# Scores placed inside and behind a two-bank mixing, and transposes moved to another bank

**Profile.** How to read it: one execution, slowest core, us unless ns; L and a number is a source line. 1 busy time by engine, 2 the same in 40 slices (tenths; PEclk the granted TensorE clock), 3 DMA queues, 4 the chain that set the end, 5 groups by cost and what they waited for, 6 DMA issues and landing times.

```text
span 53.2 us, 1903 instructions
## 1 busy us (share of the span) xinstructions
PE 47.6 (89%) x717; PEld 39.5 (74%) x717; DVE 39.6 (74%) x175; ACT 28.2 (53%) x111; POOL 40.0 (75%) x70
## 2 busy tenths in 40 slices
PE   2999999999999999999999999999999997699200
PEld 2969986575868958849778849987899996699000
DVE  2988999958999999999930399280499932999800
ACT  0290531584398459996767975759903659000000
POOL 5845878487688899998999998808990995999300
PEclk9999999999999999999999999999999999999999
DMA  0489939940000000000000000006000606072894
GB/s 0 129 269 338 285 108 273 313 123 1 6 12 0 0 0 0 0 18 0 6 0 0 12 0 0 0 0 189 20 0 12 196 1 197 0 209 70 254 345 119
DMA packets 9251, 4.67 MB, mean 88 GB/s; under 512 B 517, under 2 KB 9242, under 8 KB 9242
## 3 DMA queue, kind: packets, MB, share of 16 engines
q1 hardware_dynamic: 8532, 4.20, 26.7%
q10 hardware_dynamic: 710, 0.34, 2.2%
HBM read 2.44 MB, written 2.10 MB: 85 GB/s over the span
## 4 chain that ended last, share of the span: by engine, by line
PE 88%; DVE 2%; ACT 1%; DVEq 1%; issue 1%; POOL 0%; POOLq 0%
PE tz_ps L791 13%; PE o_ps L901 13%; PE y_ps L908 11%; PE tz_ps L776 7%; PE s_ps L799 7%; PE s_ps L864 6%; PE sx_ps L851 4%; PE o_ps L765 4%; PE sx_ps L864 3%; PE s_ps L908 3%; PE sx_ps L765 2%; PE tz_ps L765 2%; PE tz_ps L908 2%; PE o_ps L914 2%; DVE res_out L602 2%; PE y_ps L931 1%
## 5 line engine op out<-in xcount | busy, mean ns | idle before, releaser
L317 POOL TENSOR_TENSOR att<-att,x_sb 128x512 f32<-128x512 f32 (+1 forms) x9 | 10.3, 1154 | 3.2 <-DVE att L585 3.2
L278 POOL TENSOR_TENSOR rstd<-vareps,minus_half 128x2 f32<-128x2 f32 (+2 forms) x8 | 8.3, 1038 | 3.4 <-DVE vareps L539 3.2
L574 DVE TENSOR_TENSOR sm<-s_ps,mask 128x480 f32<-128x480 f32 (+3 forms) x13 | 6.6, 561 | 5.5 <-PE s_ps L799 5.4
L901 PEld LDWEIGHTS o_ps<-wv_sb,sxT 128*128 128x128 f32 x60 | 7.5, 192 | 2.1 <-issue 1.6
L445 ACT ACTIVATE sq_junk<-o_ps 128x128 f32<-128x128 f32 x30 | 7.9, 292 | 1.9 <-PE o_ps L901 1.8
L585 DVE SCALAR_TENSOR_TENSOR att<-o_ps,rstd,lnw_b 128x128 f32<-128x128 f32 x30 | 8.5, 345 | 0.1
L901 PE MATMUL o_ps<-wv_sb,sxT 128*128 128x128 f32 x60 | 7.9, 276 | 0.0
L791 PE MATMUL tz_ps<-xtT,g_sb 128*128 128x512 f32 x14 | 7.7, 628 | 0.1
L526 DVE BATCH_NORM_STATS2 stats<-x_sb 128x6 f32<-128x128 f32 x32 | 7.6, 277 | 0.1
L293 POOL TENSOR_SCALAR xt<-x_sb,rstd,shift 128x128 f32<-128x128 f32 x15 | 7.3, 496 | 0.5 <-DVE shift L550 0.2
L302 POOL TENSOR_TENSOR rstd<-vareps,minus_half 128x4 f32<-128x4 f32 x7 | 7.2, 1035 | 0.5
(11 more groups left out here) (120 smaller groups left out, 85.3 us busy)
## 6 DMA issues: line engine op xcount, KB each, us to landing
x_sb<-in_L_attn_x_dram SPq DMA_DIRECT2D x7, 256.0 KB, 4.7
out_dram<-res_out SPq DMA_DIRECT2D x7, 256.0 KB, 2.2
x_sb<-in_L_attn_x_dram SPq DMA_DIRECT2D x2, 128.0 KB, 2.5
wqkv_sb<-in_L_attn_W_qkv_dram ACTq DMA_DIRECT2D x1, 128.0 KB, 2.9
out_dram<-res_out SPq DMA_DIRECT2D x1, 128.0 KB, 2.3
out_dram<-res_out ACTq DMA_DIRECT2D x1, 128.0 KB, 2.4
wqkv_sb<-in_L_attn_W_qkv_dram ACTq DMA_DIRECT2D x1, 64.0 KB, 3.1
wf_raw<-in_L_ffn_kernel_dram SPq DMA_DIRECT2D x1, 64.0 KB, 3.5
```

Source lines behind the costliest of these rows:

```text
L278: nc.gpsimd.tensor_tensor(rstd[:, own], vareps[:, own], minus_half[:, 0:end - first], ALU.pow).then_inc(rstd_ready, 1)
L317: nc.gpsimd.tensor_tensor(att[:, own, :], att[:, own, :], x_sb[:, own, :], ALU.add).then_inc(resid_ready, 1)
L901: last = nc.tensor.matmul(bank[:, k * C:(k + 1) * C], sxT[:, col:col + C], wv_sb[:, :], start=True, stop=True)
```

**Timings so far.**

| what | us |
|---|---|
| median of 3 runs | 55.26 (55.03 to 55.34) |
| the profiled execution, its own time | 55.06 |
| its span in the trace | 53.2 |
| TensorE matmul busy | 47.6 (89%) |
| TensorE weight load busy | 39.5 (74%) |
| GpSimd busy | 40.0 (75%) |
| VectorE busy | 39.6 (74%) |
| ScalarE busy | 28.2 (53%) |
| chain that ended last, on TensorE | 88% of the span |

**Computes.**

```python
xn = layernorm(x)                                   # no weights, eps 1e-5
qkv = xn @ W_qkv + b_qkv ; q, k, v = split(qkv)
scores = (q @ k.T) / sqrt(128 * 32) * band_mask     # key j <= query i, i - j < 32
att = layernorm(scores @ v) * ln_w + ln_b
w = int4_quantise(kernel)                           # scale max|kernel| / 7
ffn = xn @ w + bias + (xn @ a) @ b
out = x + att + ffn
```

**Change tried.** The mix of a row now takes the two whole banks y_ps and tz_ps. Transposes and z use sx_ps from unit 5 on. A new argument of the mix puts the first bank of the next row's scores between its two halves, and the other two banks follow it. The feed-forward matrix is formed between the transposes and z of unit 7, and its copy gates the mix of row 2. The feed-forward products go through sx_ps, the score banks, y_ps and an attention bank. The last two units, not only the last, take the second norm in halves. Two fills with zeros move from VectorE to GpSimd, and the orders on ScalarE, VectorE and GpSimd follow.

```diff
...
-        mix_ps = [sx_ps] + s_ps
+        mix_ps = [y_ps, tz_ps]
...
-        def mixed(u, n):
-            return 2 * (u - 2 * PAIRED) + n
+        def mixed(b):
+            return 2 * (b + 1 - PAIRED)
+        def normed(u, n=0):
+            return u + 1 if u < HALVED else HALVED + 2 * (u - HALVED) + n + 1
...
+        MOVED = 5
+        def work_bank(u):
+            return tz_ps if u < MOVED else sx_ps
...
+            nc.gpsimd.memset(low_rows[0:SPAN, :], 0.0).then_inc(rows_set, 1)
...
             def evacuate_mix(b, n):
-                first = 8 * b * C + n * HTOK
-                act.wait_ge(mix_done, 2 * (b - PAIRED) + (1 if n < 2 else 2))
-                nc.scalar.activation(sxT[:, first:first + HTOK], mix_ps[n][:, 0:HTOK], ACT.Copy).then_inc(mixT_ready, 1)
+                row = sxT[:, 8 * b * C:8 * (b + 1) * C].rearrange("p (h n q) -> p n h q", h=2, n=2)
+                act.wait_ge(mix_done, b - PAIRED + 1)
+                nc.scalar.activation(row[:, n], mix_ps[n][:, :].rearrange("p (h q) -> p h q", h=2),
+                                     ACT.Copy).then_inc(mixT_ready, 1)
...
             evacuate_a()
+            normalise(22)
             evacuate_z(3)
+            normalise(23)
+            evacuate_xT(4)
             square_sums(0, o_ps[0])
-            evacuate_xT(4)
-            normalise(22)
-            normalise(23)
+            evacuate_xT(5)
+            evacuate_z(4)
             square_sums(1, o_ps[1])
-            evacuate_z(4)
+            evacuate_z(5)
+            normalise(24)
             evacuate_mix(1, 0)
             evacuate_mix(1, 1)
-            evacuate_xT(5)
-            normalise(24)
-            evacuate_mix(1, 2)
+            evacuate_xT(6)
+            square_sums(2, o_ps[0])
+            evacuate_z(6)
+            evacuate_xT(7)
+            square_sums(3, o_ps[1])
             evacuate_wf()
-            evacuate_mix(1, 3)
-            evacuate_z(5)
-            square_sums(2, o_ps[0])
-            evacuate_xT(6)
-            square_sums(3, o_ps[1])
-            evacuate_z(6)
+            evacuate_z(7)
             evacuate_mix(2, 0)
             evacuate_mix(2, 1)
-            evacuate_xT(7)
-            evacuate_mix(2, 2)
-            evacuate_mix(2, 3)
             square_sums(4, o_ps[0])
-            evacuate_z(7)
             square_sums(5, o_ps[1])
             evacuate_mix(3, 0)
             evacuate_mix(3, 1)
-            evacuate_mix(3, 2)
-            evacuate_mix(3, 3)
-            square_sums(6, o_ps[0])
+            square_sums(6, o_ps[0], 0, 1)
+            square_sums(6, sx_ps, 1, 1)
             square_sums(7, o_ps[1], 0, 1)
-            square_sums(7, sx_ps, 1, 1)
+            square_sums(7, tz_ps, 1, 1)
...
-                    dve.wait_ge(last_rstd2_ready, n + 1)
+                    dve.wait_ge(last_rstd2_ready, normed(u, n) - HALVED)
                 for k in range(n * HALF, (n + 1) * HALF):
                     t = u * TILES + k
                     last = nc.vector.scalar_tensor_tensor(att[:, t, :], bank[:, k * C:(k + 1) * C],
@@ -587,9 +598,9 @@
                 last.then_inc(att_ready, 1)
             def add_last_eps(n):
-                first = (UNITS - 1) * TILES + n * HALF
+                first = HALVED * TILES + n * HALF
                 own = slice(first, first + HALF)
-                dve.wait_ge(ssq_ready, UNITS + n)
+                dve.wait_ge(ssq_ready, HALVED + n + 1)
                 nc.vector.tensor_scalar(vareps2[:, own], ssq[:, own], EPS, None, ALU.add).then_inc(last_vareps2_ready, 1)
...
             second_norm(3, 0, o_ps[1])
-            finish(0, y_ps)
             second_norm(3, 1, o_ps[1])
             mask_scores(3, 1, 0, 0, 3 * REACH)
             mask_scores(3, 2, 1, 0, 3 * REACH)
             mask_scores(3, 3, 2, 0, 2 * REACH)
             second_norm(4, 0, o_ps[0])
-            finish(1, y_ps)
             second_norm(4, 1, o_ps[0])
+            finish(0, sx_ps)
             second_norm(5, 0, o_ps[1])
             second_norm(5, 1, o_ps[1])
-            finish(2, y_ps)
+            finish(1, s_ps[0])
+            finish(2, s_ps[1])
             add_last_eps(0)
-            finish(3, y_ps)
             add_last_eps(1)
             second_norm(6, 0, o_ps[0])
-            second_norm(6, 1, o_ps[0])
+            add_last_eps(2)
+            add_last_eps(3)
+            second_norm(6, 1, sx_ps)
+            finish(3, s_ps[2])
             second_norm(7, 0, o_ps[1])
-            finish(4, y_ps)
-            second_norm(7, 1, sx_ps)
-            finish(5, tz_ps)
-            finish(6, s_ps[0])
-            finish(7, s_ps[1], 0, 1)
-            finish(7, y_ps, 1, 1)
+            second_norm(7, 1, tz_ps)
+            finish(4, s_ps[0])
+            finish(5, s_ps[1])
+            finish(6, y_ps)
+            finish(7, o_ps[0], 0, 1)
+            finish(7, sx_ps, 1, 1)
...
             def transpose_unit(u):
-                pe.wait_ge(zT_ready, pieces(u - 1) if u > 1 else 1)
-                transpose_tiles(tz_ps, u * TILES, TILES)
+                if u == MOVED:
+                    pe.wait_ge(sxT_ready, 2)
+                else:
+                    pe.wait_ge(zT_ready, pieces(u - 1) if u > 1 else 1)
+                transpose_tiles(work_bank(u), u * TILES, TILES)
...
-            def scores(b):
-                pe.wait_ge(zT_ready, pieces(2 * b))
+            def scores(b, banks=range(3)):
                 pe.wait_ge(sm_ready, masked(b, 0))
-                if b > PAIRED:
-                    pe.wait_ge(mixT_ready, mixed(2 * b - 2, 2))
-                scores_of(b, range(0, 3))
-                pe.wait_ge(zT_ready, pieces(2 * b + 1))
-                if b > PAIRED:
-                    pe.wait_ge(mixT_ready, mixed(2 * b - 1, 1))
-                scores_of(b, range(3, 6))
-                if b > PAIRED:
-                    pe.wait_ge(mixT_ready, mixed(2 * b - 1, 2))
-                scores_of(b, range(6, 8))
+                for n in banks:
+                    pe.wait_ge(zT_ready, pieces(2 * b + min(n, 1)))
+                    scores_of(b, range(PER_BANK * n, min(PER_BANK * (n + 1), 8)))
...
             def mix_keys(t, h, n, col, first, queries, start):
                 rows = slice(h * HALF_C, (h + 1) * HALF_C)
+                lead = n // 2 * HTOK + col
                 for c in range(2):
                     own = slice(c * HALF_C, (c + 1) * HALF_C)
-                    last = nc.tensor.matmul(mix_ps[n][own, col:col + queries], xt[rows, t, own],
+                    last = nc.tensor.matmul(mix_ps[n % 2][own, lead:lead + queries], xt[rows, t, own],
                                             sm[rows, t, first:first + queries], start=start, stop=False,
                                             skip_group_check=True, tile_position=(h * HALF_C, c * HALF_C))
                 return last
-            def mix_row(b):
-                pe.wait_ge(sm_ready, masked(b, 2))
+            def mix_row(b, between=None):
+                pe.wait_ge(sm_ready, masked(b, 3))
+                if b == PAIRED:
+                    pe.wait_ge(zT_ready, pieces(MOVED - 1))
+                    pe.wait_ge(aT_ready, 1)
+                else:
+                    pe.wait_ge(mixT_ready, mixed(b - 1))
+                    pe.wait_ge(wf_ready, 1)
                 for turn in range(8):
                     place, second = divmod(turn, 2)
                     n, m = (0, 2, 1, 3)[place], (1, 3, 0, 2)[place]
-                    if turn == 2:
-                        pe.wait_ge(sm_ready, masked(b, 3))
-                    if turn in (4, 6):
-                        pe.wait_ge(mix_turned, 2 * (b - PAIRED) + place - 1)
-                    mix_keys(8 * b + 2 * n + second, 0, n, second * C, 0, HALF_C + SPAN, turn in (0, 2))
+                    if turn == 4:
+                        if between:
+                            between()
+                        pe.wait_ge(mix_turned, b - PAIRED + 1)
+                    mix_keys(8 * b + 2 * n + second, 0, n, second * C, 0, HALF_C + SPAN, turn == 0)
                     last = mix_keys(8 * b + 2 * m + second, 1, m, second * C + HALF_C, HALF_C,
-                                    HALF_C if second else HALF_C + SPAN, turn in (0, 2))
+                                    HALF_C if second else HALF_C + SPAN, turn == 0)
                     if second and m:
                         last = mix_keys(8 * b + 2 * m - 1, 1, m, 0, C, SPAN, False)
-                    if turn in (1, 3):
+                    if turn == 3:
                         last.then_inc(mix_turned, 1)
-                    if turn == 5:
-                        last.then_inc(mix_done, 1)
                 last.then_inc(mix_done, 1)
             def attention_out(u, bank, n=0, count=2):
                 if u < 2 * PAIRED:
                     pe.wait_ge(sxT_ready, u + 1)
                 else:
-                    pe.wait_ge(mixT_ready, mixed(u, n + count))
+                    pe.wait_ge(mixT_ready, mixed(u // 2))
```

(117 more changed lines are left out.)

**Predicted.** TensorE was taken to bound the kernel where the change acts and to finish 1.3 to 1.5 us earlier; VectorE and GpSimd behind it would limit the gain to about 0.6 us, for 54.65 us (range 53.9 to 55.5).

**After the run.** Slower: a run takes 3.2% more time than it did.

The kernel became slower. After the change the median is 56.53 us (56.20 to 57.03, 4 runs), and that of the kernel before, run beside it, 55.14 us. The ratio is 1.0319, with a 95% interval from 1.0257 to 1.0380. The profiled execution of after took 57.03 us, the slowest of its four, and its span is 55.2 us. Each ratio here is one of means, over the executions that lie within 1.5% of the fastest of their kernel, so it need not equal the quotient of the medians.

A forecast was written before the change was run, and what follows sets the result against it.

The forecast's parts named there:

- TensorE bounds the kernel up to 45 us: From 1 us to 45 us the chain of waits stays on TensorE almost without a break, so only its turnarounds can be gained.
- The mix's wait for its own first half: In the mix on TensorE: counted among the hidden turnarounds the change gains, at 0.1 to 0.2 us each.
- About 1.0 us of hidden turnarounds: On TensorE: two transposes, two z, two feed-forward products and the mix's wait gain 0.1 to 0.2 us each.
- The new wait for the feed-forward matrix, 0.3 us: Row 2's mix waits for ScalarE's copy of that matrix behind four squares of about 0.29 us each; a loss.
- The stall of 0.8 us on the feed-forward's bank: Feed-forward on a single bank waits behind VectorE's 0.70 us addition; with five banks it should go, gaining about 0.8 us.
- 6.9 us of work and 0.9 us of waiting: VectorE's list from unit 5's second norm on; its last addition to end near 49.8 us instead of 50.36.
- GpSimd's halved powers make the tail longer: At the end GpSimd has two more half-size powers, 1.36 us for two, in place of one whole one.
- The rival, row 2 run ahead late by ScalarE: Row 2's transposes and z fall behind ScalarE, its mix starts about 1 us late: 55.8 us; slower by over 0.5%: 0.18.

**Why the prediction was wrong.**

I had forecast 54.65 us, 0.6 us faster; it was 56.53, 1.4 us slower. The largest single cause is the mix in two banks. Its second half writes the banks of its first half, from the other half of the rows, and the kernel makes TensorE wait there until the whole first half is through (the drain). With that wait alone added to the kernel before, which kept its four banks, each of its three mixes grew from 1.61 to 1.88 us, the time went from 54.74 to 55.65 us (ratio 1.0173, 1.0087 to 1.0259), and VectorE's last addition came 0.83 us later.

In the kernel after the change the drain stands bare only in the mix of row 3 (1.87 us). In the mixes of rows 1 and 2 scores of the next row fill it, and mix and scores together took 2.9 us in each pair where they took 2.63. That makes about 0.8 us of the 1.36 us by which TensorE's way to its last attention product grew, counted from an early mark (the transpose of the weights' maximum, at 11.2 and 11.6 us).

Not all of the 0.8 us need reach the end. In the trace of after the chain leaves TensorE behind unit 4's attention product, ahead of the mix of row 3, and goes on through VectorE's list. In two kernels where VectorE came to that unit's norm earlier (row 2's attention moved forward, or unit 0's feed-forward moved back) the end lay 5.7 us behind the last attention product, and not 6.35. By that figure TensorE alone would have let this kernel end 39.9 us behind the mark (34.19 + 5.71), and it ended at 40.54; so row 3's 0.27 us would have been covered. As an estimate, about 0.55 us of the mixes' 0.8 us set the end of this kernel. No run put the four banks back into it.

- **"TensorE bounds the kernel up to 45 us."** Right of the kernel before: its way to the last attention product and its end moved together, 0.84 and 0.83 us, when the drain was added. After the change TensorE's way grew by 1.36 us and the end by 1.39, but the chain left TensorE at 39.27 us, so that the two are nearly equal is in part chance.
- **"The mix's wait for its own first half" is one of the turnarounds that go, for 0.1 to 0.2 us.** This is the step that failed, and its sign was wrong: with two banks that wait costs 0.27 us in each mix. In the kernel before, the mix went round four banks, and each wait was for products with two turns between, which were long done: its view of waits has no TensorE row in the mix. With two banks and nothing between, the wait is for the product just issued. The Trainium skill, "TensorEngine Tiling (Array Packing)", section Restrictions and Gotchas, says that different row tiles can't access one PSUM bank simultaneously and that software must ensure the synchronisation. The traces show what such a wait costs, 0.5 us of weight-load idle in three places when no scores fill it; no run left it out, so that it is needed is not shown here. I read the diff's new wait as one wait in place of two, and did not ask how far back it reached.
- **Scores placed inside the mix hide that wait.** This stands in the change and not in my sum. They did hide it, and cost as much again. Mix and scores together took 2.91 us both with the scores inside and with them behind; four banks took 2.63. Inside, the first half took 0.92 instead of about 0.81 us, and the scores 0.48 + 0.69 instead of 1.02. The extra time appears where 64x64 mix products meet 128x32 score products. The same page of the Trainium skill, section Tiling Modes, says that a change of tiling mode drains TensorE. The traces fit: one interruption, with two changes more, costs about 0.27 us. No run counted changes by themselves, so this cause is argued and not shown.
- **About 1.0 us of hidden turnarounds.** Too large by far. The turnarounds that went are z of unit 6 (1.06 to 0.86 us), the transposes of unit 5 with z of units 4 and 5 (together 0.10 less) and the feed-forward of units 1 and 2 (0.19 less), 0.49 us. Small new delays elsewhere gave back 0.38 us of it. The transposes of unit 6 and the attention product of unit 2 lost a further 0.25 us to the wait for the two copies of row 1's mix, which I had not counted; with the scores put behind the mix, that wait was gone.
- **The new wait for the feed-forward matrix, 0.3 us.** Right in kind and near in size: z of unit 7 up to the mix of row 2 took 1.29 us against 0.86. With the copy moved ahead of the four squares it took 1.05 us, and the kernel 56.07 us, with an interval that overlaps that of the change.
- **The stall of 0.8 us on the feed-forward's bank.** It did go, but it had never been on the path. I had put VectorE and GpSimd behind it and still counted the larger part of it as gain. With the stall alone taken from the kernel before, TensorE needed 1.0 us less behind its last attention product, and the kernel took 54.64 against 54.74 us, no difference. Squares, powers, norms and additions up to the end take 6.3 us from that product on; TensorE's own 5.5 us, stall and all, fit beneath them.
- **"6.9 us of work and 0.9 us of waiting" in VectorE's list, to end near 49.8 us.** Too short. From the second norm of unit 5 on the list took 8.68 us (43.48 to 52.16), 7.93 of work and 0.75 of waiting: the work was counted 1.0 us too small.
- **GpSimd's halved powers make the tail longer.** The wrong way round. With unit 6's norm whole the kernel took 57.24 us (intervals overlap) and the tail 6.88 us instead of 6.35. Halving lets the norm begin with the first half.
- **The rival, row 2 run ahead late by ScalarE.** Not it. The transposes of unit 5 and z of units 4 and 5 ran from 22.86 to 25.26 us without a wait, 2.40 us where they took 2.51. The mix of row 2 did start late, but by 0.43 us for the feed-forward matrix.

What the mixes leave of TensorE's 1.36 us, about 0.55 us, is in the trace as the wait for the matrix (0.43) and the wait for the mix's copies (0.25), less the net gain of the turnarounds (0.11). That part was read from the trace and not shown run by run. Whether the new order costs by itself stays open: bringing row 2's attention forward moved unit 4's norm 1.07 us forward against the mark, but TensorE then waited 0.75 us for the mix's copies, and the time stayed at 56.43 us.

**What to carry to other kernels.**

A wait of an engine for itself costs nothing only while it reaches back past what is still in the pipe: before a tiled product is squeezed into fewer banks, count how many turns lie between the signal and the wait. Filling such a gap with products of another tiling bought nothing here; the gap and its filling cost the same 0.27 us. A stall of the busiest engine near the end gains nothing when it goes, as long as the other engines need longer from its last product that they wait for, so measure that tail first. And count the work of the list that ends last, instruction by instruction.

**What the runs showed that I had not expected.**

- With no scores inside it, the wait in the mix is visible almost only as weight-load idle of 0.5 us in three places; the matmuls of the mix look alike in length. After the change only one such place was left, and the engine's busy time grew by 0.9 us. The length of a stage from its first start to the next stage's start told what the busy shares did not.
- Start-up varied by more than small effects: the mark stood anywhere from 10.56 to 11.62 us with nearly the same early instructions. Part of it is the pace of TensorE: two transposes just ahead of the first z took 0.43 us before the change and 0.40 after, and 0.22 us in six of the seven experiments, with the granted clock recorded at its upper level in all of them. What sets this is not shown. Another part are the loads. In the profiled execution of after, the load of the small low-rank matrix took 4.23 us in the chain and held TensorE up; in that of the kernel before it did not appear there. The mark stood 0.4 us later, which is part of the 2.0 us between the two spans and of the start-up.
- Two limits of the tail lie close together. After the change VectorE came to the eps of unit 6 straight from its additions, without a pause (45.71 us in its timeline above). With row 2's attention earlier, or unit 0's feed-forward later, it was through with them and waited for ScalarE's squares. The first of these, in the timeline of VectorE:

```profile
44.98 0.17 DVE L604 TENSOR_SCALAR vareps<-ssq 128x2 f32<-128x2 f32 x1 [0.41 <-ACT sq_junk L461]
```

In both the tail shrank from 6.35 to 5.7 us, but the last attention product came 0.7 to 0.9 us later, and the ends agree within 0.25 us.
